# ScalarE takes the silu of a chunk before the high half of the chunk ahead of it, and VectorE the product before that chunk's low half

### Which function is being tuned?

```python
x = x + L0_ffn(L0_cond(x))          # L0_ffn: norm, quantised linear, gelu, norm, quantised linear
g = jnp.einsum('bsd,edf->ebsf', h, Wg)
u = jnp.einsum('bsd,edf->ebsf', h, Wu)
expert_outs = jnp.einsum('ebsf,efd->ebsd', jax.nn.silu(g) * u, Wd)
expert_output = jnp.einsum('be,ebsd->bsd', gating_probs, expert_outs)
shared = jnp.einsum('bsf,fd->bsd', jax.nn.silu(h @ Sg) * (h @ Su), Sd)
y = (1.0 - sg) * expert_output + sg * shared
h = jax.nn.silu(gate(y)) * up(y)     # L1_ffn, width 384
x = x + down(h)
```

### Which lines change?

ScalarE's program for a position was: high half of the chunk ahead, then (at the Gelu slot) Gelu, then the silu of the chunk, then the other slots. It is now: silu of the chunk, high half of the chunk ahead, then the slot, Gelu among them. The high half of a tile's last chunk moves behind the silu of the next tile's first. VectorE's program was: low half of the chunk ahead, at the Gelu slot the statistics of Gelu, product, other slots. It is now: product, low half of the chunk ahead, slots.

```diff
@@ ScalarE, tile(t, ahead)
                 for pos in range(len(SEQ[t])):
                     g = BASE[t] + pos
-                    if pos >= 1:
+                    gate_silu(g)
+                    if g >= 1:
                         high(g - 1)
-                    if ahead is not None and pos == GELU_SLOT:
-                        layer0(pos, ahead)
-                    gate_silu(g)
                     if t > 0 and pos == 2:
                         mixture_high(t - 1)
-                    if ahead is not None and pos != GELU_SLOT:
+                    if ahead is not None:
                         for slot in slots_at(t, pos):
                             layer0(slot, ahead)
                     if t == 0 and pos in SPLIT_FIRST:
                         split_high(*SPLIT_FIRST[pos])
                 if ahead is not None:
                     layer0(END, ahead)
-                high(BASE[t + 1] - 1)
@@ behind the tiles
                 tile(t, t + 1 if t + 1 < NT else None)
+            high(BASE[NT] - 1)
             mixture_high(NT - 1)
@@ VectorE, tile(t, ahead)
                     if g >= 2:
                         take(DUE[g - 2], DUE[g - 1])
+                    multiply(g)
                     if g >= 1 and by_dve(g - 1):
                         low(g - 1)
-                    if ahead is not None and pos == GELU_SLOT:
-                        layer0(pos, ahead)
-                    multiply(g)
                     if t > 0 and pos == 3:
                         mixture_low(t - 1)
-                    if ahead is not None and pos != GELU_SLOT:
+                    if ahead is not None:
                         for slot in slots_at(t, pos):
                             layer0(slot, ahead)
```

### What did one profiled run look like?

One profiled execution on the slowest core, in us unless ns is written; L12 is line 12 of the kernel. 1 busy time (PEld: TensorE's weight loads), 2 busy tenths in 40 slices (PEclk: granted clock), 3 DMA queues, 4 the chain that ended last, 5 costly groups with the idle time before them and its releaser, 6 DMA issues.

```text
span 478.2 us, 6115 instructions
## 1 busy us (share of the span) xinstructions
PE 427.0 (89%) x1939; PEld 314.8 (66%) x1943; DVE 301.9 (63%) x611; ACT 287.2 (60%) x492; POOL 202.0 (42%) x220
## 2 busy tenths in 40 slices
PE   5964579999979799989889999999889999999996
PEld 2632356766746567867557867867557888888885
DVE  3579347577786466576866556576866664553643
ACT  4476564757878455466677455466677465555542
POOL 8021057467585343235443632335442434445230
PEclk9997579999999999999999989999999999999997
DMA  8421112012000000000000000000000000000001
GB/s 246 154 72 63 53 35 67 10 58 66 1 0 1 23 0 1 2 22 1 0 1 1 24 0 0 3 22 1 1 0 1 1 1 1 1 0 0 1 9 37
DMA packets 14767, 11.72 MB, mean 25 GB/s; under 512 B 1424, under 2 KB 11920, under 8 KB 14736
## 3 DMA queue, kind: packets, MB, share of 16 engines
q1 hardware_dynamic: 14496, 11.32, 7.6%
q10 hardware_dynamic: 240, 0.02, 0.0%
HBM read 10.28 MB, written 1.05 MB: 24 GB/s over the span
## 4 chain that ended last, share of the span: by engine, by line
PE 47%; DVE 15%; ACT 12%; issue 8%; ACTq 0%; DVEq 0%
PE down_ps L1135 5%; PE down_ps L1136 5%; PE down_ps L1137 5%; PE gate_ps L1135 5%; PE up_ps L1135 4%; PE gate_ps L1137 4%; PE gate_ps L1136 4%; PE up_ps L1137 4%; PE up_ps L1136 4%; DVE silu L933 4%; ACT h_hi L627 3%; ACT silu L633 3%; DVE hid L900 2%; ACT hid L608 2%; DVE am L903 2%
## 5 line engine op out<-in xcount | busy, mean ns | idle before, releaser
L533 POOL TENSOR_TENSOR h_lo<-silu,h_hi 128x512 fp32r<-128x512 f32 x102 | 134.1, 1316 | 164.0 <-ACT h_hi L627 163.9
L933 DVE TENSOR_TENSOR silu<-silu,up_ps 128x512 f32<-128x512 f32 x156 | 106.8, 685 | 98.5 <-PE up_ps L1137 63.5
L627 ACT ACTIVATE h_hi<-silu 128x512 fp32r<-128x512 f32 x156 | 98.4, 630 | 116.3 <-DVE silu L933 116.3
L633 ACT ACTIVATE silu<-gate_ps 128x512 f32<-128x512 f32 x156 | 91.5, 587 | 27.2 <-PE gate_ps L1137 27.1
L1135 PE MATMUL gate_ps<-xT_hi,wx_hi 128*128 128x512 f32 x144 | 63.9, 444 | 9.4 <-ACT silu L633 7.6
L1135 PE MATMUL up_ps<-xT_hi,wx_hi 128*128 128x512 f32 x144 | 60.0, 417 | 8.7 <-DVE silu L933 8.7
L927 DVE TENSOR_TENSOR h_lo<-silu,h_hi 128x512 fp32r<-128x512 f32 x54 | 38.6, 715 | 37.1 <-ACT h_hi L627 37.1
L1137 PE MATMUL up_ps<-xT_hi,wx_lo 128*128 128x512 f32 x144 | 57.4, 399 | 0.0
L1136 PE MATMUL up_ps<-xT_lo,wx_hi 128*128 128x512 f32 x144 | 57.3, 398 | 0.0
L1135 PE MATMUL down_ps<-h_hi,wx_hi 128*128 128x512 f32 x144 | 57.3, 398 | 0.0
L1137 PE MATMUL gate_ps<-xT_hi,wx_lo 128*128 128x512 f32 x144 | 57.1, 397 | 0.0
(11 more groups left out here) (202 smaller groups left out, 642.3 us busy)
## 6 DMA issues: line engine op xcount, KB each, us to landing
stage<-in_L_cond_Wg SPq DMA_DIRECT2D x8, 256.0 KB, 2.7
stage<-in_L_cond_Wu SPq DMA_DIRECT2D x8, 256.0 KB, 3.0
stage<-in_L_cond_Wd SPq DMA_DIRECT2D x8, 256.0 KB, 3.7
xin<-in_x SPq DMA_DIRECT2D x4, 256.0 KB, 2.9
out<-x_all SPq DMA_DIRECT2D x4, 256.0 KB, 2.3
x_all<-in_L_ffn_w SPq DMA_DIRECT2D x2, 256.0 KB, 3.4
b_bc<-in_L_ffn_b SPq DMA_DIRECT2D x1, 256.0 KB, 5.0
g_bc<-in_L_ffn_ln_g SPq DMA_DIRECT2D x1, 256.0 KB, 5.4
```

The lines of the kernel that those rows point to most:

```text
L533: pool.tensor_tensor(h_lo[:, g % RING, :], prod[:, g % 3, :], h_hi[:, g % RING, :].bitcast(F32), ALU.subtract).then_inc(lo_pool_ok, 1)
L627: act.activation(h_hi[:, g % RING, :], prod[:, g % 3, :], ACT.Copy).then_inc(hi_ok, 1)
L633: act.activation(silu[:, g % 3, :], gate_ps[:, g % 2, :], ACT.Silu).then_inc(silu_ok, 1)
L933: dve.tensor_tensor(prod[:, g % 3, :], silu[:, g % 3, :], up_ps[:, g % 2, :], ALU.mult)\
```

### How long did it take before?

| | |
|---|---|
| time, median of 3 runs | 481.66 us (478.7 to 482.13) |
| the profiled execution | 480.11 us, its span 478.2 us |
| TensorE (PE) busy | 427.0 us, 89% of the span |
| VectorE (DVE) busy | 301.9 us, 63% |
| ScalarE (ACT) busy | 287.2 us, 60% |
| GpSimd (POOL) busy | 202.0 us, 42% |
| TensorE busy from 70 to 180 us | 97.95 of 110 us |
| from 180 to 300 us | 113.48 of 120 us |
| from 300 to 410 us | 104.37 of 110 us |
| from 410 to 452 us | 42.00 of 42 us |

### What was predicted before the run?

TensorE bounds the kernel's middle; at most 16.3 us of waits can come back. 3.0 us at two turns in three tiles plus about 1 us of smaller silu waits: 481.7 - 4 = 477.7 us, range 472.5 to 482.5.

### What happened to the run time?

Run time went up by 0.65%.

The changed kernel took 483.45 us (median of 10 runs, lowest 482.49) against 480.75 us of the kernel before (median of 10 runs, 478.4 to 482.13): the ratio is 1.0065, with a 95% interval of 1.0039 to 1.0091. One run of the changed kernel, at 491.13 us, was in a slower state with a lower granted clock and is left out of the ratio, which is not the plain quotient of the two medians. The change made the kernel slower by 0.65%. The profiled execution took 483.01 us, its span 481.1 us. The mean granted clock of TensorE was 0.966 in it and 0.965 in the one before, so a lower mean clock does not explain the difference between the two.

A forecast was written before the change was run, and what follows sets the result against it.

The forecast's parts named there:

- No work is removed or added: Whole kernel: the change only reorders operations; the prediction counted no work as removed or added.
- a loop of 4.63 us: Second layer norm of the next tile, product to product, two chunks: 5.15 - 0.52 = 4.63 us, about what TensorE needs.
- The gain that was forecast, 4 us: TensorE's silu waits: 0.5 us at two turns in three tiles, 3.0 us, plus about 1 us for smaller waits, of 7.6.
- The waits for the product come from VectorE ... and stay for the most part.: TensorE's 8.7 us in 12 waits for the product: VectorE spends its time on the norm, so most stay.
- Gelu at zero: Gelu slot: starts 1.2 us later, but its silu is done ahead and down products fill TensorE's gap; counted zero.
- the rival: Strongest way to slower: Gelu's delay goes straight into the norm, nothing comes back, 3 x 1.2 = 3.6 us, 485.3 us.
- The rival about a down product held at a tile's border: At a tile's border: the later high half could hold a down product; no size given.

### Why was the prediction wrong?

**The main cause.** The change is slower because its new order makes GpSimd's low half of a chunk start 0.04 us ahead of VectorE's norm (the multiply-add of layer 0's second norm), nine times in three tiles, and the norm then takes 1.80 us instead of 0.79. That is 9 x 1.01 = 9.1 us more on VectorE, in a stretch where TensorE waits for VectorE's products: these waits rose from 8.7 to 19.8 us. Holding the low halves until the norm is over, with the change otherwise whole, brought the norm to 0.75 us and the time from 483.45 to 476.65 us; undoing only the swap of silu and high half on ScalarE brought the norm to 0.78 us and the time to 480.31 us.

**The step that failed: "No work is removed or added", and a loop of 4.63 us.** The prediction took the loop from product to product, 5.15 us for two chunks, and took the high half's 0.52 us out of it. That much came true: VectorE's idle time in front of the product fell from 1.38 to 0.86 us. But the prediction kept every other duration at its old length. After the change the same loop runs from 243.28 to 248.92 us, which is 5.64 us, and the sum is exact: 5.15 - 0.52 + 1.01 = 5.64. The missing term is an operation that becomes longer because of what runs beside it. GpSimd's low halves were not in the sum at all. The trace of the kernel before held a sign of it: the first norm of each of these tiles took 1.54 us, beside an addition on GpSimd, where the others took 0.79.

```profile
235.57 1.18 POOL L510 TENSOR_TENSOR xin<-xin,b_bc 128x512 f32<-128x512 f32 x1
235.76 1.54 DVE L900 SCALAR_TENSOR_TENSOR hid<-hid,a,be_bc 128x512 f32<-128x512 f32 x1
```

The norm went from 0.79 to 1.80 us when a low half on GpSimd started 0.04 us ahead of it; the product, with one input from PSUM, kept its 0.69 us beside such low halves, and the maximum with one input its 0.69 us. The page "SBUF — State Buffer" of the Trainium skill, in the section "Who interferes with whom", states that a VectorE instruction with two inputs in SBUF contends with a GpSimd instruction that reads SBUF; in "SBUF: two separate sides" it states that whichever of the two starts first gets the shared port pair for its whole instruction. The traces agree as to which operations suffer: the norm, which reads `hid` and `be_bc` from SBUF, and not the other two. As to the length they differ a little: of the 1.26 us that a low half of 1.30 us still had to run, the norm lost about 1.06, against the 0.74 us that it takes alone.

**The gain that was forecast, 4 us.** The mechanism was right, and its size about right, the latter in part by luck. With the low halves held, the waits for the silu fell from 7.6 to 2.4 us, 5.2 us and not 4, while the waits for the product rose from 8.7 to 10.1 us. That kernel was 3.1 us faster than the kernel before by the medians (476.65 against 479.75), or 4.2 us by the ratio of 0.9913; the kernel before with the same hold gained nothing (480.12 us). The collision, 6.8 us between the change with and without the hold, outweighed it.

**"The waits for the product come from VectorE ... and stay for the most part."** They more than doubled, for the reason above. The prediction saw that VectorE's norm was what these waits hang on, and did not ask what the new order would do to the norm.

**Gelu at zero, and the rival.** The strongest way to slower had been that Gelu starts 1.2 us later in each tile, a silu and a high half, and that this goes straight into the norm: 485.3 us. The 1.2 us was misread: the high half stood ahead of Gelu in the old order too, so Gelu moves behind one silu only, 0.58 us, and the rival's price is 1.7 us in three tiles, 483.4 us. That is almost the measured time, so the number alone cannot tell the two apart; the runs do. With Gelu alone put back in its old place the kernel took 483.25 us, still 0.71% slower than the kernel before, and with the swap undone and Gelu left late it took 480.31 us, as fast as before. So Gelu is not the main cause. Whether its cost is zero, as the prediction counted, is not shown: it can be up to about 2 us, since the profiled execution with Gelu put back took 481.12 us against 483.01.

The rival about a down product held at a tile's border is not borne out: TensorE waited 0.7 us, in two waits, for a low half in front of down products, before and after alike.

**The range.** 472.5 to 482.5 us left out 483.45, since no term for contention stood on the side of slower. That the change by 0.65% fell among the outcomes within 1%, which had the largest chance, 0.56, is luck: it is a gain that was forecast and a larger loss that was not.

**What stays open.** How much more could be had is not shown: with the hold, the longest norms still took 1.14 to 1.17 us, and 10.1 us of waits for the product were left. The wait for `mrow_lo`, a result of layer 0's pooling, rose from 0.3 to 2.1 us with the change, stayed there with the hold and went back to 0.3 with the swap undone. In the changed kernel one multiply-add ahead of it, of 2 x 256, took 1.56 us beside a GpSimd operation instead of 0.47, so this looks like the same collision; no run took it out alone.

### What carries over to other kernels?

When a change of order releases two engines from one event, compare the lengths of the two chains: if they are nearly equal, the operations at their ends will run together at every turn, and one of them may take more than twice its time, as the norm did here (0.79 to 1.80 us). Before carrying durations over from a trace, look for the same operation with two durations in it; what ran beside the long one is the price of a collision that the new order may make the rule. And an engine that is idle most of the time still belongs in the sum if its operations lengthen those of the engine that sets the pace, as GpSimd's did here, busy for 42% of the span. Where the collision is a matter of order, a wait that puts the idle engine second can be cheap: it gave 6.8 us here, and cost nothing that could be measured in the kernel before (480.12 against 479.75 us).

### What did the runs show of the hardware?

- A `scalar_tensor_tensor` of 128 x 512 with both tensors in SBUF took 0.73 to 0.75 us with GpSimd idle, and 1.80 us where a `tensor_tensor` of GpSimd had started 0.04 us ahead of it. It lost about 0.2 us less than the GpSimd operation still had to run, at these four leads: 0.79 us with 0.24 us left (before), 1.14 us with 0.58 us left (the change with the hold), 1.54 us with 0.99 us left (before), 1.80 us with 1.26 us left (after). GpSimd pays too: its pair of low halves took 2.99 us beside a norm and 2.54 us with the norm already over.
- In the changed kernel, behind the longest wait for a product (1.90 us, until 239.44 us), the granted clock of TensorE was 0.50 from 240 to 243 us, the 1.2 GHz level, and a matmul took 0.63 us instead of 0.40; from 243.5 us it was 1.00 again. TensorE had formed down, gate and up products without a gap from 231.8 us until the wait. The slower matmuls did not lengthen the loop there: from product to product it took 2.21 us (241.07 to 243.28) against 2.72 us before (238.32 to 241.04), about the 0.52 us of the high half less. The changed kernel had one more such stretch in layer 1, from 288 to 291 us, and the kernel before one from 284 to 287 us.
